# Doing the work between attention calls piece by piece inside them

## The chip, the cores and the metric

The kernel runs on one core of a Trainium2 chip. The core has a matrix engine (TensorE, PE in the profile), VectorE (DVE), ScalarE (ACT), GpSimd (POOL) and SyncE (SP), each with an instruction stream of its own that runs in program order; the streams meet only at semaphores. Transfers (DMA) are issued from the streams of SyncE, ScalarE and GpSimd. The metric is the device time of one execution in microseconds (us). Before the change the median of three runs is 1858.94 us (1858.2 to 1859.6).

## The reference

Two batch elements of 1024 tokens with 256 channels pass through four layers. `b` is the batch element, every attention has 16 heads of 16 channels, and `ctx` holds 77 context rows.

```
x0   x += attention(q = adaln(x), k, v = adaln(ctx)) @ Wp + bp            cross-attention, 77 keys
s1   x += gate * (attention(q, k, v = modulate(ln(x))) @ W + b)           self-attention, 1024 keys
x1   x += attention(q = ln(x), k, v = ln(ctx)) @ W + b                    cross-attention, 77 keys
m1   x += gate * (gelu(modulate(ln(x)) @ W1 + b1) @ W2 + b2)
w2   x += gate * (attention in windows of 128 tokens, shifted by 64)
t2   x += gate * (cross-attention over the 16 largest of 77 scores)
m2   x += gate * (silu(a) * b' @ W2 + b2),  a, b' = halves of modulate(ln(x)) @ W1
moe  x += sigmoid(...) * (three experts, weighted by a router, @ W + b)
```

The scale, shift and gate of each layer are products of silu(condition) with weights: the three modulation stages `mods`.

## The kernel before

All activations stay in the core's memory. Each layer is done for batch element 0, then 1. A call is one layer of one batch element: x0 b=0, x0 b=1, s1 b=0, and so on. `schedule` writes out one list of stages, and each engine walks the same list and does its part of each stage.

**An attention call** (`attn`) goes over 8 pairs of heads. For the exponential the row maximum is needed beforehand, so scores are formed twice. A first-pass unit (`first_pass`, L653, L661) forms scores with the queries on the partitions; VectorE takes their maxima (`maxima`, L1324, L1326); these are transposed (`turn` within attn, L673) and written by two small transfers into a spare row of q (L1817), where the second product subtracts them. A step (`scores`, L707, L701) forms the scores again with the keys on the partitions, ScalarE takes the exponential (L1041), and every second step TensorE multiplies with v (`values`, L734, L730). Self-attention has 128 steps and 128 first-pass units, the other kinds 16 steps and 16 units. `side_plan` lets the units run ahead: a call begins with 21 units (self), 6 (cross, window) or 4 (top), then each step is followed by one unit. After each pair VectorE normalizes (`normalize`, L1386 to L1395), and SyncE packs the pair's heads into `ht` by four or more transfers (`pack`, L1833). In t2 VectorE finds the 16 largest scores in several instructions per unit (`keep_top`), GpSimd and ScalarE make the weights.

**Between two calls** stand, for the call after them and the one before them:

- `norm`: layer-norm statistics on VectorE (L1272, L1277), the power on GpSimd, and the scaling on GpSimd (L1668, for "relaxed" norms) or VectorE (L1284). It stands just ahead of a call, and where it is relaxed VectorE does it after the call's first units and GpSimd under the call.
- `turn`: 16 transposes (L612), two ScalarE evacuations for each half (L989), one VectorE difference for each half (L1291); the two float16 parts of the normalized input.
- `proj`: q (and for s1, w2 also k and v), each product split in three float16 products (L518), evacuated by ScalarE (L955) and VectorE (L1250). `ckv` gives a cross call's k and v from the context, for both batch elements.
- `stack` and `stack_in`: each half of q and k is written to a DRAM scratch tensor (SyncE, L1794) and read back in another order, six transfers for each half (L391): the first half's by SyncE, the second's by ScalarE. A read-back waits until the call before has used the half for the last time.
- GpSimd sets q's spare rows to zero (L1696, L1697).
- `post`: the output product of the call before (L518), 32 matmuls in two groups, and the residual update on VectorE (`update`: one instruction, L1424, or two with a gate, L1433 and L1435).

For consecutive calls n and n+1 the list reads: attn n, turn of n+1, proj of n+1, post of n, norm of n+2, attn n+1. Post of n feeds the norm of n+2, the same batch element in the next layer.

PSUM has four slots. Within a call the scores and units take three in turn (`open_slot` with "third"), the outputs use the fourth and half of it; between calls all four are taken in turn. The exponentials lie in a ring of seven rows in `area`, where between calls also the buffers `st` and `tmp32` of proj and turn lie. Weights are fetched and split by GpSimd (`split_weights`) at marked places.

## Time and profile before

| | |
|---|---|
| median of three runs | 1858.94 us |
| the profiled execution, its own time | 1860.17 us |
| its span | 1858.4 us |
| TensorE matmuls busy | 1341.5 us (72%) |
| VectorE busy | 1253.6 us (67%) |
| ScalarE busy | 679.0 us (37%) |
| GpSimd busy | 526.3 us (28%) |

The span is what the profile covers of an execution. A busy share is a mean over stages with different limits. The granted clock of TensorE is given as a share of 2.4 GHz; it has two levels, 1.0 and 0.5, and a value between them is a mean over a stretch. A row of the windows view gives a stretch, its length, the busy time of PE, PE's weight loads (PEld), DVE, ACT and POOL with the number of instructions, the granted clock, the DMA engines' busy share and GB/s. A row of the timeline gives the start, the length from there to the end, engine, line and operation, written and read tiles, the count, and in brackets how long the engine stood idle before it and what ended that.

### The profile page before, as it was taken

The page shows a single profiled execution, that of the slowest core. Times are in us where ns is not written, and L with a number is a line of the kernel's source. Part 1 is how long each engine was busy: PE and PEld are TensorE (multiplying, and loading weights), DVE is VectorE, ACT ScalarE, POOL GpSimd, SP SyncE. Part 2 cuts the span into 40 slices and gives each one's busy share as a digit, 9 for nine tenths or more (in the row PEclk, how much of TensorE's full clock was granted, in tenths as well). Part 3 has the DMA queues.
Part 4 walks back from the last instruction along what each step waited for, and adds up shares of the span by engine and source line. Part 5 has one row for each costly group of instructions (what it writes and reads, how often), then busy time and mean ns, then how long its engine had stood idle before and what let it go on. Part 6 is the DMA issues. An engine that isn't in the chain of part 4 may idle for free. (4 is left out here: it accounts for less than half of the span.)

```text
span 1858.4 us, 25370 instructions
## 1 busy us (share of the span) xinstructions
PE 1341.5 (72%) x9073; PEld 699.1 (38%) x9073; DVE 1253.6 (67%) x3124; ACT 679.0 (37%) x820; POOL 526.3 (28%) x388
## 2 busy tenths in 40 slices
PE   2676867777677786778876664545447998999996
PEld 2432611112311113325554443323324556655565
DVE  8567388884788856675537466996997875434443
ACT  0243125666156673244423241331332211334431
POOL 6344025001030003332306452763762700000000
PEclk9765769999789997658996766556557999799998
DMA  5422601000500003311043613003003200000000
GB/s 174 117 59 53 138 10 55 7 7 9 114 4 7 7 7 84 83 34 31 1 91 80 137 31 74 1 9 71 1 10 111 80 1 12 1 1 12 12 13 12
DMA packets 57854, 81.71 MB, mean 44 GB/s; under 512 B 18557, under 2 KB 29058, under 8 KB 57474
## 3 DMA queue, kind: packets, MB, share of 16 engines
q1 hardware_dynamic: 43906, 55.09, 11.6%
q10 hardware_dynamic: 10272, 13.47, 4.1%
q0 software_dynamic: 3552, 11.54, 2.1%
q8 instruction: 73, 1.20, 0.3%
q14 instruction: 51, 0.42, 0.1%
HBM read 52.05 MB, written 17.25 MB: 37 GB/s over the span
## 5 line engine op out<-in xcount | busy, mean ns | idle before, releaser
L1041 ACT ACTIVATE area<-psum 128x1024 f32<-128x1024 f32 (+1 forms) x352 | 346.0, 1028 | 371.8 <-PE psum L707 312.9
L1324 DVE TENSOR_REDUCE mhalves<-psum 128x2 f16<-128x1024 f32 x256 | 307.0, 1224 | 37.9 <-PE psum L653 32.2
L734 PE MATMUL psum<-area,vs 128*32 128x512 f32 (+1 forms) x1408 | 232.2, 740 | 9.9 <-ACT area L1041 5.3
L707 PE MATMUL psum<-qs,ks 49*128 49x512 f16 (+1 forms) x640 | 139.4, 447 | 67.2 <-DVE mhalves L1324 25.5
L1660 POOL TENSOR_SCALAR vare<-mv 128x8 f32<-128x8 f32 x16 | 4.0, 248 | 588.5 <-DVE mv L1277 524.9
L653 PE MATMUL psum<-ks,qs 49*128 49x512 f16 x512 | 108.4, 423 | 74.1 <-ACT area L1041 49.6
L518 PE MATMUL psum<-ht,wm 128*128 128x512 f16 x576 | 133.4, 394 | 14.3 <-ACT area L1065 8.4
L695 PE MATMUL psum<-identf,vs 128*77 128x128 f32 x256 | 63.7, 428 | 99.1 <-POOL vs L1724 99.1
L707 PEld LDWEIGHTS psum<-qs,ks 49*128 49x128 f16 (+1 forms) x640 | 32.0, 104 | 260.6 <-issue 117.2
L1696 POOL MEMSET qs<- 1x4096 uint32 x10 | 35.0, 3504 | 329.0 <-PE psum L707 312.2
L1326 DVE TENSOR_REDUCE m<-psum 128x8 f16<-128x616 f32 (+1 forms) x96 | 88.2, 934 | 47.7 <-PE psum L661 46.9
L518 PE MATMUL psum<-wm,area 128*128 128x256 f16 (+1 forms) x904 | 112.8, 286 | 6.2 <-DVE area L1564 2.4
L661 PE MATMUL psum<-ks,qs 49*128 49x77 f16 (+1 forms) x1024 | 57.6, 262 | 69.3 <-ACT area L1036 22.3
L1250 DVE SCALAR_TENSOR_TENSOR area<-psum,cols,area 128x1024 f16<-128x1024 f32 (+1 forms) x34 | 37.9, 1123 | 102.7 <-ACT area L955 102.7
L518 PE MATMUL psum<-ht,wa 128*128 128x512 f16 x336 | 86.7, 423 | 27.7 <-issue 27.7
L518 PEld LDWEIGHTS psum<-wm,area 128*128 128x128 f16 (+1 forms) x904 | 95.5, 106 | 20.4 <-DVE area L1564 2.7
L518 PE MATMUL psum<-wa,ht 128*128 128x256 f32 (+1 forms) x512 | 95.3, 346 | 9.1 <-issue 5.4
L695 PEld LDWEIGHTS psum<-identf,vs 128*77 128x77 f32 x256 | 51.6, 246 | 124.4 <-POOL vs L1724 124.4
L518 PE MATMUL psum<-ks,area 128*128 128x256 f16 x672 | 82.7, 281 | 11.7 <-issue 6.7
L518 PEld LDWEIGHTS psum<-ht,wm 128*128 128x128 f16 x576 | 57.5, 101 | 88.9 <-issue 17.7
L518 PEld LDWEIGHTS psum<-wa,ht 128*128 128x128 f32 (+1 forms) x512 | 81.0, 160 | 22.7 <-issue 10.1
L1542 DVE TENSOR_TENSOR area<-onorm,area 128x512 f16<-128x512 f32 x56 | 38.8, 693 | 74.2 <-ACT area L1111 74.2
(207 smaller groups left out, 2428.9 us busy)
## 6 DMA issues: line engine op xcount, KB each, us to landing
scratch<-area SPq DMA_DIRECT2D x28, 512.0 KB, 5.3
ht<-onorm SPq DMA_DIRECT2D x288, 32.0 KB, 2.0
qs<-scratch SPq DMA_DIRECT2D x60, 128.0 KB, 4.1
qs<-scratch ACTq DMA_DIRECT2D x60, 128.0 KB, 4.4
ks<-scratch SPq DMA_DIRECT2D x24, 128.0 KB, 4.0
ks<-scratch ACTq DMA_DIRECT2D x24, 128.0 KB, 6.7
stage<-in_L_xcond_w_m_dram POOLq DMA_DIRECT2D x12, 256.0 KB, 3.4
stage<-in_L_xcond_e_w_dram POOLq DMA_DIRECT2D x12, 256.0 KB, 3.1
```

Source lines behind the costliest of these rows:

```text
L518: mm = pe.matmul(dst, lhs, rhs, start=(i == 0), stop=(i == len(pairs) - 1))
L653: mm = pe.matmul(sl[k][:, j * 512:(j + 1) * 512], qs[lo:lo + HALF, p, t * P:(t + 1) * P], ks[lo:lo + HALF, 2 * p + j, n * 512:(n + 1) * 51 ...
L661: mm = pe.matmul(sl[k][:, j * 512 + t4 * nk:j * 512 + (t4 + 1) * nk], qs[lo:lo + HALF, p, t * P:(t + 1) * P], ks[lo:lo + HALF, 2 * p + j, ...
L695: mm = pe.transpose(sl[k][0:S, lo:lo + P], src[:, j, t4, :], identf[:, :])
L707: mm = pe.matmul(sl[k][0:nk, j * 512:(j + 1) * 512], ks[lo:lo + HALF, 2 * p + j, at_:at_ + nk], qs[lo:lo + HALF, p, qh * 512:(qh + 1) * 51 ...
L734: mm = pe.matmul(o[32 * c:32 * c + 32, :], vs[0:nk, vt, 2 * p + j, :], e[qh][0:nk, j, :], start=(kt == 0), stop=(kind != "self" or kt == T ...
L1041: act.activation(pr[0:nk, n % RP, :], src[0:nk, :], ACT.Exp, scale=SCALE).then_inc(free(("s", a, b, i)), 1)
L1250: dve.scalar_tensor_tensor(out=st[:, j % 2, 1, 0:n], in0=src[:, 0:n], scalar=cols[:, col:col + 1], in1=st[:, j % 2, 0, 0:n], op0=ALU.add, ...
L1324: dve.tensor_reduce(mhalves[:, p % 2, n, :, t:t + 1], src, AX.X, ALU.max, negate=True).then_inc(free(("p1", a, b, p, u)), 1)
L1326: dve.tensor_reduce(m16[:, p % MP, :, 4 * u:4 * u + 4], src[:, :, 0:4 * nk].rearrange("p j (q s) -> p j q s", q=4), AX.X, ALU.max, negate= ...
L1542: dve.tensor_tensor(hid3[:, 1, ch, :], hid32[:, ch % 2, :], hid3[:, 0, ch, :], ALU.subtract).then_inc(sem("low"), mark("low", "moe", b, r, ...
L1696: pool.memset(v[ROWM:ROWM + 1, :], 0)
```

## The change

A table `BESIDE` says for each attention call after which of its steps which pieces run. Every engine that walks the call does its part of a step's pieces at the end of that step. In call n there stand: the output product of call n-1 (two pieces), the norm for call n+1 (statistics, then scaling), its turn (two pieces), its projections (one piece for each half of q and k, two for v), and the reading back of the first halves. The second halves are read back at the end of the call. The mods stages 1 and 2 move into x0's first and s1's first call. Around the MLP layers the stages stay between calls.

```diff
+def proj_pieces(a, b):
+    both = ATT[a]["kind"] in ("self", "win")
+    keys = [] if both or b else [("ckv", a, m) for m in range(CC)] + [("ckvv", a)]
+    return keys + [("proj", t, a, b, m) for t, m in split_order(a)] + ([("projv", a, b, g) for g in range(2)] if both else [])
+def spread(*runs):
+    out = {}
+    for first, apart, pieces in runs:
+        for n, s in enumerate(pieces):
+            out.setdefault(first + apart * n, []).append(s)
+    return out
+    cross = dict(post=2, norm=4, turn=(8, 1), proj=(10, 1), load=14)
+    self_ = dict(post=2, norm=5, turn=(20, 2), proj=(26, 4), load=72)
+    top = dict(post=1, norm=3, turn=(6, 1), proj=(8, 1), load=12)
+    def chain(t, a, b, norm, before=None):
+        runs = []
+        if before:
+            runs.append((t["post"], 1, post_pieces(*before)))
+        runs.append((t["norm"], 1, [("norm", *norm), ("scale", *norm)]))
+        runs.append((*t["turn"], turn_pieces(*norm)))
+        if a:
+            runs += [(*t["proj"], proj_pieces(a, b)), (t["load"], 1, [("in", a, b, 0)])]
+        return runs
+    early = dict(norm=1, turn=(5, 1), proj=(7, 1), load=13)
+        ("x0", 0): spread(*chain(early, "x0", 1, (0, 1)), (10, 2, [("mods", 1), ("weights", "ada2")])),
+        ("x0", 1): spread(*chain(dict(cross, load=15), "s1", 0, (1, 0), ("x0", 0))),
+        ("s1", 0): spread(*chain(self_, "s1", 1, (1, 1), ("x0", 1)), (10, 1, [("weights", "x0")]), (80, 8, [("mods", 2), ("weights", "m1")])),
+        ("s1", 1): spread(*chain(self_, "x1", 0, (2, 0), ("s1", 0))),
+        ("x1", 0): spread(*chain(cross, "x1", 1, (2, 1), ("s1", 1)), (9, 1, [("weights", "s1")])),
+        ("x1", 1): spread(*chain(cross, None, None, (3, 0), ("x1", 0))),
+        ("w2", 0): spread(*chain(early, "w2", 1, (4, 1))),
+        ("w2", 1): spread(*chain(dict(cross, load=15), "t2", 0, (5, 0), ("w2", 0))),
+        ("t2", 0): spread(*chain(top, "t2", 1, (5, 1), ("w2", 1))),
+        ("t2", 1): spread(*chain(top, None, None, (6, 0), ("t2", 0))),
+    out = [("prep",), ("norm", 0, 0), ("scale", 0, 0), ("mods", 0), *turn_pieces(0, 0), *proj_pieces("x0", 0),
+           ("in", "x0", 0, 0), ("in", "x0", 0, 1)]
+    for a in ("x0", "s1", "x1"):
+        out += [("attn", a, b) for b in range(B)]
+    out += [*post_pieces("x1", 1), ("weights", "x1"), ("norm", 3, 1), ("scale", 3, 1),
...
```

The pieces take their PSUM slot from the three that the call's scores use. On TensorE, and in the same way on ScalarE (after the step's exponential), VectorE (after the step's maxima and normalization) and SyncE (after the step's small transfers and packs):

```diff
                     side(ahead[i])
                     if qh and i > 1:
                         values(i - 3)
+                    for s in BESIDE[a, b].get(i, ()):
+                        run[s[0]](*s[1:])
...
+        def ring_of(*s):
+            return "third" if s in inside else None
```

GpSimd does a call's norm in the order of the calls (in t2 after the step's own work) and splits weights afterwards. SyncE now reads back all of q and k, and a transfer of zeros from DRAM takes the place of GpSimd's setting of q's spare rows:

```diff
-            elif t == "q":
-                eng.wait_ge(sem("qzero"), 1)
...
+            if t == "q":
+                for par in range(2):
+                    lo = 64 * par + ROWM
+                    eng.dma_start(dst_[lo:lo + 1], zrow).then_inc(sem(name), mark(name, a, b, by=16))
...
-            def proj(a, b):
-                prev = call_before(a, b)
-                if prev:
-                    filled(pool, last_reader(*prev, HP - 1))
-                else:
-                    pool.wait_ge(sem("qzero"), 1)
-                v = qs[:].rearrange("p a b -> p (a b)").bitcast(U32)
-                pool.memset(v[ROWM:ROWM + 1, :], 0)
-                pool.memset(v[64 + ROWM:64 + ROWM + 1, :], 0).then_inc(sem("mzero"), mark("mzero", a, b))
...
+                if per == 2:
+                    pack(HP - 2)
+                following = [s for s in inside if s[0] == "in" and call_before(*s[1:3]) == (a, b)]
+                for s in following:
+                    bring(*s[1:3], 1)
+                pack(HP - 1)
```

In the start-up the zeros come first on SyncE (`sp.dma_start(zrow, qs[0:1, 0:HP // 2, :])`), after VectorE has cleared them, and VectorE no longer clears all of q and k. To make room, the two heads of a pair share columns of `ks` (they lie on other partitions), v is stored with 17 columns a head instead of 32, in two buffers used in turn (matmuls still read 32 columns, into the next head), and `st` and `tmp32` get a place of their own beside `ks`, so that they no longer share memory with the exponentials:

```diff
-        ks = sb("ks", [P, H, L], F16)
-        vs = sb("vs", [P, TB, H, 32], F32)
+        kreg = sb("kreg", [P, 8192], F32)
+        vreg = sb("vreg", [P, 2 * VBUF], F32)
+        ks = kreg[:, 0:4096].bitcast(F16).rearrange("p (a n) -> p a n", a=HP)
+        st = kreg[:, 4096:6144].bitcast(F16).rearrange("p (r s n) -> p r s n", r=2, s=2)
+        tmp32 = kreg[:, 6144:8192].rearrange("p (c n) -> p c n", c=CC)
```

## Rows read from the trace of the kernel before

**Rows 1.** Windows, each from a call's first maximum to the next's.

```profile
73.60:144.60 71.00, 47.28 (x312) 19.93 (x306) 44.43 (x80) 23.89 (x23) 31.29 (x25) 0.64 0.34 96
144.60:237.40 92.80, 74.58 (x446) 41.03 (x440) 51.82 (x100) 24.95 (x24) 24.21 (x14) 0.65 0.42 89
237.40:485.40 248.00, 178.68 (x1178) 48.34 (x1176) 191.09 (x205) 134.14 (x136) 45.85 (x41) 0.92 0.12 31
485.40:719.70 234.30, 170.42 (x1130) 43.40 (x1132) 185.54 (x205) 131.76 (x136) 23.25 (x13) 0.91 0.11 22
719.70:787.20 67.50, 48.16 (x312) 20.99 (x308) 43.49 (x80) 21.89 (x22) 31.35 (x25) 0.63 0.32 73
787.20:843.10 55.90, 39.25 (x257) 16.20 (x252) 38.73 (x75) 20.38 (x20) 16.95 (x12) 0.52 0.17 34
972.50:1063.50 91.00, 58.63 (x679) 40.78 (x674) 56.16 (x84) 27.16 (x29) 54.09 (x50) 0.71 0.47 110
1063.50:1150.30 86.80, 52.05 (x623) 35.78 (x618) 56.80 (x111) 24.88 (x26) 25.93 (x17) 0.66 0.35 65
1150.30:1295.50 145.20, 70.16 (x392) 43.02 (x392) 125.68 (x833) 42.65 (x54) 85.47 (x54) 0.56 0.13 26
1295.50:1419.90 124.40, 60.69 (x321) 38.53 (x322) 112.06 (x801) 39.17 (x50) 76.57 (x50) 0.52 0.04 9
```

**Rows 2.** Windows: s1's steady stretch, x1's first call, two gaps, sum of eight gaps.

```profile
261.50:429.20 167.70, 121.66 (x860) 25.21 (x858) 148.02 (x160) 106.11 (x108) 38.84 (x39) 0.96 0.07 20
...
719.70:763.00 43.30, 31.00 (x227) 9.06 (x222) 35.02 (x71) 15.89 (x16) 30.11 (x25) 0.50 0.28 65
...
452.00:485.40 33.40, 26.44 (x134) 16.06 (x134) 14.52 (x12) 7.70 (x7) 1.69 (x1) 0.90 0.51 120
698.70:719.70 21.00, 15.33 (x86) 10.39 (x86) 11.01 (x12) 5.30 (x7) 1.73 (x1) 0.96 0.50 120
...
sum 257.30, PE 185.22 PEld 125.29 DVE 116.64 ACT 57.82 POOL 33.98; mean PE 23.15 PEld 15.66 DVE 14.58 ACT 7.23 POOL 4.25
```

**Rows 3.** Groups of instructions in 80 us of s1 (330 to 410 us).

```profile
L1324 DVE TENSOR_REDUCE mhalves<-psum 128x2 f16<-128x1024 f32 x53 | 64.2, 1226 | 8.5 <-PE psum L653 7.1
```

**Rows 4.** Timeline (start, us, engine, line, ...): s1's gap, then x1's first call.

```profile
464.82 4.91 PE L518 MATMUL psum<-ht,wa 128*128 128x512 f16 x22
...
724.27 2.70 DVE L1272 BATCH_NORM_STATS2 stats<-x 128x6 f32<-128x256 f32 x8
...
728.10 1.02 ACT L1041 ACTIVATE area<-psum 77x1024 f32<-77x1024 f32 x1 [16.54 <-PE psum L707]
...
729.93 10.48 POOL L1668 TENSOR_SCALAR xn<-x,mv,rstd 128x256 f32<-128x256 f32 x8
...
762.48 3.52 PE L612 MATMUL psum<-identf,xn 128*128 128x128 f32 x16 [1.92 <-DVE area L1391]
...
769.61 6.77 PE L518 MATMUL psum<-ht,wa 128*128 128x512 f16 x24 [3.61 <-issue]
773.89 1.11 ACT L955 ACTIVATE area<-psum,cols 128x1024 f16<-128x1024 f32 x1 [5.64 <-PE psum L518]
775.11 1.28 DVE L1250 SCALAR_TENSOR_TENSOR area<-psum,cols,area 128x1024 f16<-128x1024 f32 x1 [5.60 <-ACT area L955]
776.22 7.07 PE L518 MATMUL psum<-wa,ht 128*128 128x256 f32 x32
...
779.37 2.85 SPq L391 DMA_DIRECT2D qs<-scratch  x6
...
786.72 0.96 PE L661 MATMUL psum<-ks,qs 49*128 49x77 f16 x24 [3.42 <-DMA qs<-scratch]
```

**Rows 5.** Timeline of TensorE: the third modulation stage, columns and gate rows.

```profile
219.99 7.50 PE L518 MATMUL psum<-silc,wm 128*128 128x2 f32 x48
229.25 7.40 PE L518 MATMUL psum<-wm,area 128*128 128x256 f32 x24 [1.76 <-DVE area L1240]
```

**Rows 6.** Timeline of VectorE in the start-up.

```profile
41.34 8.04 DVE L1222 TENSOR_SCALAR modc<-modc 128x4 f32<-128x4 f32 x2
```

More of the change, by code:

```diff
@@ L156, in schedule, with in_order @@
+def in_order(sched):
+    out = []
+    for s in sched:
+        out.append(s)
+        if s[0] == "attn":
+            plan = BESIDE[s[1:]]
+            out += [piece for step in sorted(plan) for piece in plan[step]]
     return out
@@ L202, in build @@
     seen, count, ring, turn_of = {}, {}, [0], [0]
-    sched = schedule(stop)
-    stages = [s[0] for s in sched]
+    plan_beside()
+    sched = schedule()
+    flat = in_order(sched)
+    inside = [s for plan in BESIDE.values() for pieces in plan.values() for s in pieces]
     with ExitStack() as ctx:
@@ L922, in gated3, with nothing @@
                     mm.then_inc(sem(f"full{k}"), 1)
-            run = {"prep": prep, "mods": mod_stage, "ckv": ckv, "norm": lambda i, b: None, "turn": ln, "proj": proj, "attn": attn, "post": post,
+            def nothing(*_):
+                pass
+            run = {"prep": prep, "mods": mod_stage, "ckv": ckv, "ckvv": ckvv, "norm": nothing, "scale": nothing, "turn": ln, "proj": proj,
+                   "projv": projv, "in": nothing, "weights": nothing, "attn": attn, "post": post,
                    "up": lambda m, b: mlp(m, b, False),
@@ L1435, in update, with post @@
                     dve.tensor_tensor(xs, tmp, xs, ALU.add).then_inc(sem("xu"), mark("xu", s, b, r))
-            def post(a, b):
-                for g in range(2):
-                    update(a, b, g, ATT[a]["gate"])
+            def post(a, b, g):
+                update(a, b, g, ATT[a]["gate"])
             def mlp(m, b, lowering):
@@ L1585, in gated3, with nothing @@
                 dve.wait_ge(sem("xu"), at("xu", "moe", b, 2 * r + 1))
-            run = {"prep": prep, "mods": mod_stage, "ckv": ckv, "norm": ln, "turn": turn, "proj": proj, "attn": attn,
+            def nothing(*_):
+                pass
+            run = {"prep": prep, "mods": mod_stage, "ckv": ckv, "ckvv": ckvv, "norm": ln, "scale": scale, "turn": turn, "proj": proj,
+                   "projv": projv, "in": nothing, "weights": nothing, "attn": attn,
                    "post": post, "up": lambda m, b: mlp(m, b, False),
@@ L1591, in _ @@
             for s in sched:
[L1592 to L1595 removed]
+                run[s[0]](*s[1:])
         @block.gpsimd
@@ L1922, in _ @@
                 run[s[0]](*s[1:])
-            if "probs3" not in stages:
-                last = next(s for s in reversed(sched) if s[0] in ("attn", "down"))
-                for b in range(B):
-                    for r in range(2):
-                        sp.wait_ge(sem("xu"), at("xu", last[1], b, r))
-                sp.dma_start(out_v, x[:]).then_inc(sem("stored"), mark("stored", "all", by=16))
             sp.wait_ge(sem("stored"), at("stored", "all"))
```

508 lines of the change are left out of this document (226 added, 282 removed).

## The prediction, made before the changed kernel ran

> **What bounds the kernel now.** I read the page first, then cut the span with the windows view at the first score maximum of every attention call, and last read the boundaries and the steady stretch of a long call instruction by instruction. From one call's first maximum to the next the ten periods last 71.0 to 248 us [rows 1]. In the long calls, the self-attention s1, VectorE is the limit: 148.0 of 167.7 us in the steady stretch, 53 maxima of 1.23 us with only 8.5 us idle before them [rows 2, 3]. TensorE is busy 121.7 us there, the granted clock is 0.96, near the higher of its two levels (2.4 GHz) [rows 2]. Between calls lies a gap with no maximum and no exponential: 33.4 us after s1's first batch, 21.0 us after its second, and after x1's first 67.5 less 43.3, so 24.2 us; eight such gaps make 257.3 us [rows 1, 2]. There the next call's transposes, projections, and the round trip through DRAM run one behind the other [rows 4]. The short calls (x0, x1, w2) are no engine's: in x1's first, TensorE is busy 31.0 of 43.3 us at a clock of 0.50, the lower level of 1.2 GHz, and VectorE 35.0 [rows 2].
>
> The change puts the gap's work into the calls. So the question is not how long the gaps are, but how much each call grows. I count T from a call's first maximum.
>
> **What a moved piece costs in s1.** Each engine runs its pieces at the end of a step, in its own program order. At step i TensorE issues the scores, one first-pass unit, every second step the values, then the piece; VectorE takes the maximum of that same unit and then its part of the same piece. VectorE cannot pass over the piece to the next maximum, though that unit's scores are soon ready. So the limiting engine waits for TensorE and ScalarE in every piece. A q or k projection is 12 matmuls: 22 of this form take 4.91 us in full-clock time, so 2.7 us [rows 4]. Then come the 1.11 us of ScalarE's evacuation and VectorE's 1.28 us [rows 4], and about 0.4 us for the handovers (estimated from starts in rows 4: 769.61 to 773.89, 773.89 to 775.11). Hidden are the one maximum that VectorE runs meanwhile, 1.2 us, and some 0.3 us of waits that a step has anyway (8.5 us over 53 maxima is 0.16 for each, and a piece spans nearly two). Loss: 2.7 + 1.1 + 1.3 + 0.4 - 1.5 = 4.0 us.
>
> By the same rule: a v piece has the same columns and no ScalarE part, 2.7. A turn piece (8 transposes, half of 3.52 us and at a higher clock, so 1.5; two ScalarE instructions, 2.2; VectorE 1.2) is 3.8. An output-product piece is 16 of the 32 matmuls that took 7.07 us, so 3.5 us, and one VectorE instruction: 3.6, and 1.0 more in the odd step, where the values stand ahead of it. The norm is 2.70 us of statistics and about 0.7 of aggregation, 3.4 in all [rows 4]; the scaling runs on GpSimd and is hidden behind fifteen steps. For s1's first batch: 4 x 4.0 + 2 x 2.7 + 2 x 3.8 + 8.2 + 3.4 = 40.6 us. There too goes the third modulation stage: 7.50 us of column products and 7.40 us of gate rows [rows 5], with 0.8 of VectorE after them, less 1.5: 14.2. The call was 248.0 - 33.4 = 214.6 us; it becomes 269, and the next can start at once: **+21**. For the second batch: a gated product has two VectorE instructions, so 10.6; norm 3.4, turn 7.6, two q pieces 8.0, the three small context pieces 2.3 (estimate, from 128-row fp32 products of about 1 to 2 us): 32. 234.3 - 21.0 + 32 = 245: **+11**. If VectorE paid only its own instructions the two would come to -14 and -6: the lower bound of this cost. The upper one adds a full piece of 4.0 us for each of the mods' four slots, +16.
>
> **The short calls.** There the moved work is one chain: product of the call before, update, norm, scaling, turn, projection, DRAM, first pass. I follow it in x1's first batch. The first exponential stands at T+8.4 (728.10) [rows 4]; the last packs and, new, the q loads stand ahead of the maxima rows on SyncE's queue, so T+10.5. The 43.3 us of the call less these 8.4 and a tail of some 4.5 leave 30.4 us for sixteen steps, 1.9 each (an estimate), so the product at step 2 begins at T+15.5. Two pieces of 3.5 with a step between them, and a gated update: T+27. VectorE's step 4, T+30. From the start of the statistics to that of the scaling 5.7 us pass, and the scaling takes 10.5 [rows 4]: T+46. TensorE reaches the turn of step 8 at about T+38 and waits 8 us; nothing behind it can pass, neither scores nor values. Turns and evacuations: T+54. The first q piece 3.4 to 4.1, evacuation 2.6: T+61. Writing it to DRAM hides under steps 11 to 14, with the second q piece: T+70. SyncE packs, then issues eight loads at step 14; six took 7.35 us from first issue to first pass (779.37 to 786.72) [rows 4], eight about 8.2: T+79. The period was 67.5: **+11**. It was shorter because the norm and the scaling ran under the call, and only turn, projection and the trip followed it.
>
> The others by difference. x0's first batch has no product, but the second modulation stage, 9 to 12 us (two thirds of rows 5), lands in it: T+82 against 71.0, **+11**. x0's second batch carries six projection pieces at 5.5 us a step; loads wait for step 15: T+97 against 92.8, which held the third modulation stage: **+4**. x1's second batch has no projection, but its own product comes after the stalled steps: T+73 against 55.9 (843.1): **+17**. w2's first has an early norm, six pieces: T+89 against 91.0, **-2**. w2's second has VectorE do the scaling (no 10.5 us): T+86 against 86.8, **-1**. In t2 VectorE's own work, the moved part with it, is 125.7 of 145.2 us [rows 1]; a unit of top-k is some 7 us of it (a sixteenth, less the rest), under which a TensorE piece of 3.5 hides. So a period keeps the 125.7 and, I take, 11 of the 19.5 idle us: 137, **-8**. Its second batch gains the first's product, norm, scaling and turn on VectorE, 5.0 + 3.4 + 2.7 (as long as the statistics of the same eight tiles) + 2.5, and 2 of waits: **+16**, since its own product follows later.
>
> Edits at no cost in the sum: the split ones rows of k and the two v buffers (same matmul shapes); q's zero row by DMA instead of GpSimd (two more loads of six, counted above). In the start-up, GpSimd's removed memsets free two tiny VectorE instructions that took 8.04 us [rows 6]; 3.5 of it is the memset's share (estimate: its half of that stall), and the zero row's load ahead of all others gives 1.5 back: **-2**.
>
> Sum: -2 + 11 + 4 + 21 + 11 + 11 + 17 - 2 - 1 - 8 + 16 = +78. The profiled execution took 1860.2 us (span 1858.4), 1.2 above the median of 1858.9: 1937 us.
>
> The Trainium skill's page Perfetto Trace Analysis, section Optimization Strategy, says that where the most contended engine changes over time, interleaving the regimes may help. It speaks for the change, and the trace agrees that the regimes differ (VectorE is busy 148.0 of 167.7 us in s1's steady stretch, 14.5 of 33.4 in the gap behind it). The page TensorE: Matmul & The Clock Gate, part 1, says that the throttled clock is the default and activity releases it. The first short call of x1 stayed at 0.50 with TensorE busy 31.0 of 43.3 us, so I take no gain; by the page, with the pieces added, the six short calls would run faster.
>
> The foot of my own range is worked out from rows alone: at the higher level the 7.07 us of the product would lose half and the 6.77 us of the projection about a third [rows 4], together 5.8, so 6 us in each of the six short calls: 1937 - 36 = 1901, and I round down to 1895.
>
> **Rivals.** *Overlap works* (0.26): TensorE runs so far ahead that VectorE finds each piece ready, and the calls grow only by VectorE's moved work. For it: s1's TensorE has a quarter of its time free [rows 2]. Against it: a slot ring of three, and the same step number on all engines. In the eight gaps, 257.3 us, VectorE is busy 116.6 [rows 2], so up to 141 us could go; the serial chain of the short calls leaves about half of that: 1788. It decides once the calls grow by less than the 257 us that the gaps give; I forecast 257 + 80 = 337. *SyncE is the bound* (0.10): it takes the half of the loads that ScalarE issued, and at the end of a short call packs already follow each other. 5 us more in eight calls: 1977. *It cancels* (0.04): within 4 us, 0.2%, which is what a measurement here can tell.
>
> **Numbers.** My case, 0.60, spans 1895 to 1965: the higher clock in all short calls at its foot; at its head the upper bound of the s1 cost, +16, and some 12 for the short calls, whose steps are estimates. The range for all, 1800 to 1985, leaves out over half of the overlap rival and a part of SyncE's. Faster by over 0.2%: 0.26, same 0.04, slower 0.70.
>
> **What would show it.** Right: in s1's window of projection pieces (steps 26 to 46) VectorE idle, waiting for ScalarE's evacuation, and fewer maxima per us; in x1's first call one stall of some 8 us of TensorE before the transposes, released by GpSimd; call-to-call periods near 269, 245 and 79 us. Wrong: s1 periods below 235, or no stall at the transposes, since then pieces overlap; wrong too if SyncE's queue is the releaser before first passes.

## The result, and the profile after

The changed kernel took 1965.9 us in the median (1965.1 to 1966.6), the kernel before, run beside it, 1858.6: a ratio of 1.058 (95% interval 1.056 to 1.060). The forecast was 1937 and slower; the time lies in the wide range (1800 to 1985), 29 us above the number and 1 us above the head of the range of the author's own case (1965). The profiled execution has a span of 1963.3 us against 1858.4, so 104.9 us have to be found in it.

The windows view of the changed kernel, again from each call's first maximum to the next one's, in the order and with the columns of [rows 1] (start:end, length, then busy time of TensorE, weight loads, VectorE, ScalarE and GpSimd, granted clock, DMA share, GB/s). The line that starts at 917.53 is the stretch from the first update by x1's second product to w2; 1521.73 is the same update of t2.

```profile
72.35:156.60 84.25, 49.45 (x336) 24.06 (x330) 40.57 (x85) 22.25 (x22) 25.07 (x23) 0.62 0.32 82
156.60:251.36 94.76, 56.83 (x356) 27.44 (x358) 46.61 (x85) 24.59 (x24) 16.95 (x12) 0.68 0.32 62
251.36:517.49 266.13, 205.41 (x1252) 63.40 (x1248) 187.98 (x216) 135.09 (x136) 38.96 (x39) 0.87 0.18 39
517.49:758.11 240.62, 178.56 (x1138) 45.13 (x1138) 183.92 (x204) 132.56 (x136) 16.24 (x11) 0.89 0.09 19
758.11:838.64 80.53, 47.23 (x304) 21.28 (x304) 43.73 (x81) 21.64 (x22) 24.29 (x23) 0.66 0.27 59
838.64:917.53 78.89, 48.40 (x273) 23.51 (x274) 39.35 (x80) 20.36 (x20) 16.96 (x12) 0.57 0.12 26
917.53:1052.70 135.17, 110.87 (x734) 73.02 (x734) 67.19 (x102) 53.70 (x81) 19.15 (x11) 0.93 0.20 42
1052.70:1149.67 96.97, 48.48 (x648) 31.09 (x644) 53.06 (x81) 26.83 (x29) 46.73 (x48) 0.71 0.46 97
1149.67:1242.87 93.20, 50.47 (x608) 35.12 (x608) 55.54 (x92) 24.19 (x26) 7.18 (x4) 0.65 0.26 49
1242.87:1379.37 136.50, 63.91 (x400) 40.16 (x400) 125.71 (x832) 42.84 (x55) 78.88 (x52) 0.63 0.13 28
1379.37:1521.73 142.36, 63.71 (x353) 42.82 (x354) 123.39 (x832) 39.15 (x50) 78.84 (x52) 0.60 0.07 15
```

Set beside the periods before, each line answers to one term of the sum:

| | before | after | change | forecast |
|---|---|---|---|---|
| start-up | 73.6 | 72.4 | -1.2 | -2 |
| x0 first, second | 71.0, 92.8 | 84.3, 94.8 | +13.3, +2.0 | +11, +4 |
| s1 first, second | 248.0, 234.3 | 266.1, 240.6 | +18.1, +6.3 | +21, +11 |
| x1 first, second | 67.5, 55.9 | 80.5, 78.9 | +13.0, +23.0 | +11, +17 |
| m1 stretch | 129.4 | 135.2 | +5.8 | 0 |
| w2 first, second | 91.0, 86.8 | 97.0, 93.2 | +6.0, +6.4 | -2, -1 |
| t2 first, second | 145.2, 124.4 | 136.5, 142.4 | -8.7, +18.0 | -8, +16 |
| the rest | 438.5 | 441.6 | +3.1 | 0 |

No period that was forecast to grow shrank; w2's two, forecast to shrink, grew. The rest is code that the change hardly touches; over the kernels of the experiments its length ran from 435 to 442 us, so some 3 us of one execution's line are noise.

**x1's first call** came out nearly step by step. The timeline of the changed kernel there (start, us, engine, line; T is 758.11), read against [rows 4]:

```profile
769.27 5.70 PE L556 MATMUL psum<-wa,ht 128*128 128x256 f32 x16 [0.26 <-ACT area L1075]
781.39 1.23 DVE L1467 TENSOR_TENSOR x<-kreg,x 128x1024 f32<-128x1024 f32 x1
790.51 10.49 POOL L1699 TENSOR_SCALAR xn<-x,mv,cols 128x256 f32<-128x256 f32 x8
794.33 0.90 PE L652 MATMUL psum<-identf,xn 128*128 128x128 f32 x3 [0.71 <-ACT area L1075]
801.05 0.47 PE L652 MATMUL psum<-identf,xn 128*128 128x128 f32 x1 [0.85 <-POOL xn L1699]
812.22 5.28 PE L556 MATMUL psum<-ht,wa 128*128 128x512 f16 x12 [2.73 <-DVE ht L1326]
828.89 2.87 SPq L425 DMA_DIRECT2D qs<-scratch  x6
831.80 0.57 SPq L429 DMA_DIRECT2D qs<-zrow  x2
837.19 0.96 PE L701 MATMUL psum<-kreg,qs 49*128 49x77 f16 x24 [9.11 <-DMA qs<-zrow]
```

The updates end at T+24.5 (forecast 27), the scaling at T+42.9 (46), TensorE comes to the turn at T+36.2 (38). There it waits for GpSimd tile by tile: eight transposes fill 794.33 to 801.5, with five waits of 0.53 to 0.85 us (3.9 us in all) where the forecast had one of 8. The turns are through at T+54 (54), the first pass starts at T+79 (79). Some of this closeness is luck: the product began at T+11.2 (forecast 15.5) and its pieces took 5.70 and 3.72 us (3.5 each), and the turn's first subtraction took 3.08 us instead of 1.2 (last section). At the end two things hold the next call: TensorE waits for the loads of q, and VectorE for a pack, until 838.01, just ahead of its first maximum at 838.64:

```profile
838.01 0.71 DVE L1419 STREAM_TRANSPOSE onorm<-area 128x512 f32<-128x512 f32 x1 [5.67 <-DMA ht<-onorm]
```

**s1's first call, step by step.** Each of its 128 maxima after the first 21 belongs to one step, so the distance between their starts gives the price of a step (us, from the timelines of both kernels):

| steps | before | after | what the change put there |
|---|---|---|---|
| start to 0 | 27.5 | 24.5 | (the norm of before left this place) |
| 2 to 5 | 5.3 | 13.2 | output product, two pieces |
| 5 to 9 | 5.8 | 7.8 | norm |
| 20 to 26 | 9.0 | 16.3 | turn, two pieces |
| 26 to 50 | 36.1 | 59.1 | four q and k pieces, two v pieces |
| 79 to 89 | 15.0 | 30.7 | third modulation stage |

All other steps together differ by 1.1 us. The forecast had 8.2, 3.4, 7.6, 21.4 and 14.2 for the five; they cost 7.8, 2.0, 7.3, 23.0 and 15.7. What the profile did not settle is why a piece of 12 matmuls costs VectorE 4 to 5 us. The groups of instructions in steps 26 to 50 (334.6 to 393.7 us) show three waits in a ring (the groups' columns are busy us, mean ns, and idle us before them with the releaser, as in [rows 3]):

```profile
L1357 DVE TENSOR_REDUCE mhalves<-psum 128x2 f16<-128x1024 f32 x25 | 30.0, 1224 | 8.9 <-PE psum L693 8.8
L1282 DVE SCALAR_TENSOR_TENSOR kreg<-psum,cols,kreg 128x1024 f16<-128x1024 f32 x4 | 5.1, 1284 | 10.4 <-ACT kreg L1002 10.4
L747 PE MATMUL psum<-qs,kreg 49*128 49x512 f16 x50 | 10.8, 428 | 6.9 <-DVE kreg L1282 4.6 <-DVE mhalves L1357 1.9 <-ACT area L1075 0.2
```

VectorE waits 10.4 us for ScalarE's evacuations, as forecast, and 8.9 us over 25 maxima where [rows 3] had 8.5 over 53; in its two v pieces it waits 2.8 us more for TensorE. But the last line says something that the prediction had only as an argument against a rival: TensorE waits for VectorE's part of the piece, because scores, first pass and pieces share three slots.

### The profile page after: what moved, and what is told of

Its sections match the earlier page's. It is cut to its first block and busy times, and to the rows that moved or that the text cites. A ratio compares the mean times of both kernels' runs of the same rounds, so it can differ in the third digit from the quotient of the medians.

```text
span 1963.3 us, 25296 instructions
## 1 busy us (share of the span) xinstructions
PE 1344.9 (69%) x9073; PEld 698.9 (36%) x9073; DVE 1233.4 (63%) x3127; ACT 678.9 (35%) x820; POOL 447.6 (23%) x360
## 5 line engine op out<-in xcount | busy, mean ns | idle before, releaser
L776 PE MATMUL psum<-area,vreg 128*32 128x512 f32 (+1 forms) x1408 | 217.3, 694 | 9.2 <-ACT area L1075 6.4
L747 PE MATMUL psum<-qs,kreg 49*128 49x512 f16 (+1 forms) x640 | 136.1, 434 | 74.3 <-DVE mhalves L1357 24.2
L693 PE MATMUL psum<-kreg,qs 49*128 49x512 f16 x512 | 112.2, 439 | 70.9 <-ACT area L1075 33.1
L556 PE MATMUL psum<-wa,ht 128*128 128x256 f32 (+1 forms) x512 | 120.3, 400 | 39.0 <-DVE kreg L1465 22.5
L556 PE MATMUL psum<-ht,wm 128*128 128x512 f16 x576 | 129.5, 386 | 14.2 <-ACT area L1101 8.3
L701 PE MATMUL psum<-kreg,qs 49*128 49x77 f16 (+1 forms) x1024 | 55.0, 254 | 106.5 <-DMA qs<-zrow 82.5
L652 PE MATMUL psum<-identf,xn 128*128 128x128 f32 x256 | 60.2, 384 | 75.6 <-DVE xn L1320 24.1
L556 PE MATMUL psum<-wm,area 128*128 128x256 f16 x864 | 101.7, 279 | 5.7 <-DVE area L1595 2.4
L556 PE MATMUL psum<-ht,wa 128*128 128x512 f16 x336 | 89.9, 426 | 19.2 <-DVE ht L1326 13.7
L735 PE MATMUL psum<-identf,vreg 128*77 128x128 f32 x256 | 49.6, 357 | 72.1 <-POOL vreg L1743 47.0
L556 PEld LDWEIGHTS psum<-wm,area 128*128 128x128 f16 x864 | 86.2, 100 | 18.9 <-issue 3.9
L556 PE MATMUL psum<-kreg,area 128*128 128x256 f16 x672 | 83.4, 282 | 11.7 <-issue 6.7
L556 PE MATMUL psum<-ht,kreg 128*128 128x512 f16 x336 | 83.0, 383 | 0.0
```

Source lines behind the costliest of these rows:

```text
L556: mm = pe.matmul(dst, lhs, rhs, start=(i == 0), stop=(i == len(pairs) - 1))
L652: mm = pe.transpose(sl[k][:, t * P:(t + 1) * P], xn[:, t, c * P:(c + 1) * P], identf[:, :])
L693: mm = pe.matmul(sl[k][:, j * 512:(j + 1) * 512], qs[lo:lo + HALF, p, t * P:(t + 1) * P], ks[lo:lo + HALF, p, n * 512:(n + 1) * 512], star ...
L701: mm = pe.matmul(sl[k][:, j * 512 + t4 * nk:j * 512 + (t4 + 1) * nk], qs[lo:lo + HALF, p, t * P:(t + 1) * P], ks[lo:lo + HALF, p, at_:at_ ...
L735: mm = pe.transpose(sl[k][0:S, lo:lo + P], src[:, j, t4, :], identf[:, :])
L747: mm = pe.matmul(sl[k][0:nk, j * 512:(j + 1) * 512], ks[lo:lo + HALF, p, at_:at_ + nk], qs[lo:lo + HALF, p, qh * 512:(qh + 1) * 512], star ...
```

## The experiments

All edits are on the changed kernel; "1965.9" is its time. Each run was timed beside the kernel before, whose median was 1857.9, 1861.6, 1860.7 and 1862.0 us in the four sets; differences of a few us between runs of different sets are not told apart. Lengths of calls and steps are those of one profiled execution.

**A piece's TensorE time, twice.**

```diff
+                twice = 2 if ("proj", t, a, b, m) in twice_of else 1
-                for n in range(2):
+                for n in list(range(2)) * twice:
                     mm = accumulate3(sl[k][:, n * 512:(n + 1) * 512],
...
```

> TensorE issues the eight projection pieces inside the two s1 calls twice (the same products again into the same slot, so the values stay as they are); nothing else changes. If VectorE has to wait for TensorE in every piece (my case), each of the eight costs its 2.7 us again: +21.6 us over the changed kernel's 1965.9, so 1987 (1982 to 1991). If TensorE runs ahead of VectorE and its spare quarter hides the pieces, the second copy should hide as well: +0 to +8 us.

1985.0 us, +19.1, as the first case said. Steps 26 to 50 of s1's first call went from 59.1 to 71.8 us (2.1 for each of six pieces), steps 26 to 54 of its second from 54.1 to 61.0. What TensorE does in a piece isn't hidden; the rival "overlap works" falls here, for s1.

**VectorE's part one step later.**

```diff
-                    for s in BESIDE[a, b].get(i, ()):
-                        run[s[0]](*s[1:])
+                    later = ("turn", "proj", "projv", "ckv", "ckvv") if kind == "self" else ()
+                    for s in BESIDE[a, b].get(i, ()):
+                        if s[0] not in later:
+                            run[s[0]](*s[1:])
+                    for s in BESIDE[a, b].get(i - 1, ()):
+                        if s[0] in later:
+                            run[s[0]](*s[1:])
```

> Inside the two s1 calls VectorE does its part of each turn and projection piece one step later, behind the next maximum; TensorE and ScalarE keep their steps. If VectorE stands in its own order waiting for the evacuation (my case), it now has one more maximum to run in that wait: about 1.2 us back in each of 15 pieces, -12 to -18 us, 1948 to 1954. If instead the piece itself on TensorE starves VectorE (no scores are issued behind it), the next maximum is late by the same piece and little comes back: 0 to -4 us, 1962 to 1966. If pieces were hidden already: no change.

1979.6 us: 13.7 slower, which neither theory had. Steps 26 to 50 took 69.2 us. The same three groups there (334.3 to 403.5 us):

```profile
L1357 DVE TENSOR_REDUCE mhalves<-psum 128x2 f16<-128x1024 f32 x24 | 29.6, 1232 | 30.1 <-PE psum L693 29.9
L1282 DVE SCALAR_TENSOR_TENSOR kreg<-psum,cols,kreg 128x1024 f16<-128x1024 f32 x4 | 5.1, 1267 | 0.0
L747 PE MATMUL psum<-qs,kreg 49*128 49x512 f16 x50 | 11.5, 455 | 11.5 <-DVE kreg L1282 6.8 <-DVE vreg L1338 3.0 <-ACT area L1075 1.6
```

The 10.4 us for ScalarE are gone, as intended. In their place VectorE waits 30.1 us for first-pass scores, because TensorE now waits 9.8 us, not 4.6, for VectorE to give the piece's slot back. So VectorE's order alone is not the cause: letting it past took its wait away and gave nothing back. The wait goes round the ring of slots, and to shorten it at one station lengthens it at another. The granted clock was lower too, 0.80 in this stretch against 0.87 in the changed kernel, so not all of the 10.1 us that the steps grew need be the ring's.

**The pieces out of the ring.** The values' accumulator alternates between two half slots; from a few steps into a head pair the other half is idle. Here s1's q, k and v pieces are cut into halves of 512 columns and take that half slot, at steps 24 to 58.

```diff
+HALF_STEPS = [24, 26, 28, 36, 38, 40, 42, 44, 52, 54, 56, 58]
...
+            def idle_half(i):
+                return 2 + 2 * ((i // 16 + 1) % 2)
...
+                k = open_slot(pe, (t, a, b, m, n), idle_half(step_now[0]))
+                mm = accumulate3(sl[k][:, 0:512], [(hl(w, c, slice(lo, lo + P)), hl(hts[:, b], c, slice(n * 512, (n + 1) * 512))) for c in range(CC)])
```

> The q, k and v pieces inside the two s1 calls leave the ring of three slots that they share with scores and first pass: each is cut into halves of 512 columns, in the half slot that the values' accumulators leave idle, one half every second step or rarer; VectorE does its part one step later. The same arithmetic. If a piece costs because it holds a slot of the ring until VectorE is through with it (my new theory), steps 26 to 50 of s1's first call, 59.1 us against 36.1 before, lose more than half of the 23 us, and s1's second call some 6: -15 to -20 us on 1965.9, 1946 to 1951. If it costs because TensorE's own 2.7 us come ahead of the next scores (my first theory's core), halves cost the same in sum: -5 to 0, 1961 to 1966.

> As the run before, but VectorE does its part of a half in the same step. If VectorE's order is a price of its own beside the slot (it stands in each of the 16 halves for TensorE and ScalarE), this is 8 to 16 us slower than with the part one step later. If the shared slot is all, it is the same within 3 us.

1945.3 and 1941.1 us, 20.6 and 24.8 below the changed kernel. The groups of the second, with VectorE in the same step (334.5 to 375.2 us; its line numbers are shifted):

```profile
L1432 DVE TENSOR_REDUCE mhalves<-psum 128x2 f16<-128x1024 f32 x26 | 30.8, 1223 | 0.9 <-PE psum L740 0.6
L1349 DVE SCALAR_TENSOR_TENSOR kreg<-psum,cols,kreg 128x512 f16<-128x512 f32 x7 | 5.2, 748 | 4.0 <-ACT kreg L1059 4.0
L794 PE MATMUL psum<-qs,kreg 49*128 49x512 f16 x50 | 9.7, 386 | 1.6 <-DVE mhalves L1432 1.4
```

TensorE no longer waits for VectorE's part of the piece, and VectorE's wait for scores falls from 8.9 to 0.9 us. Steps 26 to 79, which hold all later halves, took 86.1 us against 102.8 after and 79.8 before: of 23.0 us, 6.3 are left, for the same arithmetic. And with halves in their own slot the order of VectorE has no price: with its part in the same step the kernel was no slower (4 us faster, where 8 to 16 slower was expected). Together with the run that set VectorE's part one step later, this shows that a piece's price in the ring is not its arithmetic alone: it holds one of three slots until three engines are through with it. But this run changes more than the slot. The pieces are also half as large and stand further apart, and the granted clock differs: in steps 26 to 50 of the kernel before, the changed kernel, the run with VectorE later and this one (columns as in [rows 1]) it was

```profile
307.60:343.70 36.10, 26.61 (x196) 5.70 (x194) 31.48 (x33) 23.71 (x25) 5.37 (x6) 1.00 0.07 19
334.60:393.70 59.10, 50.25 (x292) 14.72 (x290) 38.24 (x39) 28.41 (x29) 0.00 (x0) 0.87 0.11 39
334.30:403.50 69.20, 54.75 (x292) 15.86 (x292) 38.99 (x38) 28.15 (x29) 0.00 (x0) 0.80 0.09 33
334.50:375.20 40.70, 35.86 (x236) 9.09 (x234) 35.48 (x41) 27.76 (x32) 0.00 (x0) 1.00 0.16 56
```

No run had halves in the ring, or whole pieces in a slot of their own, so how the 16.7 us saved divide between slot, size, spacing and clock is not shown. The Trainium skill's page Perfetto Trace Analysis, section Optimization Strategy, says that gaps which repeat on the engine that should be full can mean that there are too few buffers for the next tile; the 8.9 us falling to 0.9 agree. The same section's remark that interleaving may help, weighed in the prediction, is not borne out here: s1's first call was 266.1 us with the pieces in the ring and 249.0 with the halves, the period before was 248.0, and no version ran faster than the kernel before.

**The scaling on VectorE in the short calls.**

```diff
-        relaxed = [s for s in inside if s[0] == "norm" and s[1] != 5 and s[1] != 6]
+        relaxed = [s for s in inside if s in (("norm", 1, 1), ("norm", 2, 0))]
```

> In x0, x1 and w2's first call the scaling of the norm runs on VectorE (2.7 us) instead of GpSimd (10.5 us); s1's two stay on GpSimd. If the chain norm, scaling, turn, projection sets the end of the short calls (my case), TensorE's wait at the turn (5 to 8 us in a call) goes and VectorE pays 2.7 us and a wait of about 2 us for the standard deviation: -2 to -4 us in each of five calls, 1946 to 1956. If SyncE's queue sets their end: no change, since the loads leave at the same step behind the same packs (1964 to 1968).

1949.6 us, -16.3, in the range of the chain theory. x0's calls became 2.5 and 3.0 us shorter, x1's two 2.2 and 0.9, w2's first 5.9: 14.5 in all. The turn of x1's first call in this run's timeline:

```profile
784.64 2.67 DVE L1320 TENSOR_SCALAR xn<-x,mv,cols 128x256 f32<-128x256 f32 x8 [0.98 <-POOL cols L1693]
793.52 1.97 PE L652 MATMUL psum<-identf,xn 128*128 128x128 f32 x8
```

Eight transposes in 1.97 us without a wait, where they had taken 7.2. Not all of the gain is this wait: in each of the five calls the turn's first subtraction on VectorE, 2.73 to 3.47 us in the changed kernel because it met an instruction of GpSimd (last section), took 1.23 us here, 9.4 us less in sum. The run doesn't separate the two.

**The loads earlier.**

```diff
-    cross = dict(post=2, norm=4, turn=(8, 1), proj=(10, 1), load=14)
+    cross = dict(post=2, norm=4, turn=(8, 1), proj=(10, 1), load=12)
...
-    early = dict(norm=1, turn=(5, 1), proj=(7, 1), load=13)
+    early = dict(norm=1, turn=(5, 1), proj=(7, 1), load=11)
```

> In the short and the top-k calls SyncE starts the read-back two steps earlier; all else as changed. If SyncE's queue and the loads behind it set the start of the next call (the rival that I gave 0.10), the six calls with a read-back in them gain 3 to 8 us each where packs stand ahead of the loads (w2's first most): 1930 to 1948. If the pieces' own chain sets it (my case), SyncE only waits longer for the projected half to be written, and packs behind it come later: 1960 to 1968.

1960.3 us, -5.6, with single runs from 1956.1 to 1965.2. Only w2's first call (4.8 us shorter) and t2's first (3.1) gained clearly; x0's first became 2.2 longer. In w2, where a pack is six transfers and the read-back brings k as well, SyncE's queue is late. For the other calls the run does not rule the queue out, since it changes the queue's order and not its length: in x1's first call the first pass came 3.2 us earlier (T+75.9, T being 761.57 here), but the packs that now stood behind the loads held VectorE, and the call was only 1.1 us shorter:

```profile
837.45 0.96 PE L701 MATMUL psum<-kreg,qs 49*128 49x77 f16 x24 [5.83 <-DMA qs<-zrow]
838.26 0.71 DVE L1419 STREAM_TRANSPOSE onorm<-area 128x512 f32<-128x512 f32 x1 [4.91 <-DMA ht<-onorm]
```

**Half of the change undone, by calls.** Turns, projections and read-back stand behind the call again, once in s1 alone, once in x0, x1's first and w2 alone.

```diff
+    for call in [('s1', 0), ('s1', 1)]:
+        moved = [s for step in sorted(BESIDE[call]) for s in BESIDE[call][step] if s[0] not in ('post', 'norm', 'scale', 'mods', 'weights')]
+        BEHIND[call] = moved + [("in", *s[1:3], 1) for s in moved if s[0] == "in"]
```

> In the two s1 calls the turns, projections and the read-back stand behind the call again, on all engines; product, norm and modulation stay inside. By the step table of s1 the pieces cost 30 us inside the first call and 18 inside the second; behind it they cost a gap as before, 33.4 and 21.0 us less what the product took there, some 2. If the two ways are worth the same (my case): +0 to +6 us, 1966 to 1972. If work inside overlaps with the call, its undoing costs the gaps: +20 us or more, 1986 and up.

> In x0's two calls, x1's first and w2's two the turns, projections and the read-back stand behind the call; product, norm and scaling stay inside, so that the scaling on GpSimd has the rest of the call to hide under. If the chain inside the short calls is what makes them long (my case), x0's second call loses some 10 us, x0's first 3, x1's first 5, w2's first 6 and w2's second none: -24, 1935 to 1950. If they are long because of the product and the packs, the gap comes on top: +10 us or more, 1976 and up.

1975.3 us for s1, 9.4 slower: to have this work inside s1 is worth a little even in the ring (3.5 and 6.6 us by call), far less than the gaps. 1957.0 us for the short calls, 8.9 faster, a third of what I expected. And little of that is in the calls that were edited: x0's second became 8.1 us shorter, x0's first 2.4 and w2's second 5.0 longer, x1's first (80.2) and w2's first (97.2) stayed where they were, 0.8 us less in sum; most of this execution's gain lies in the code behind t2, which this edit leaves alone (435.3 us against 441.6). So over these calls the turns and projections cost the same inside and behind; what lengthens them against before is then the product inside and what hangs on it, or the read-back.

**All calls but s1's as before.** The product goes back into the gap, where it runs during the read-back.

```diff
+            out += first + [("in", name, b, 0)] + second + [("in", name, b, 1)] + [s for s in pieces if s[0] == "projv"]
+        return out + [s for p in post for s in post_pieces(*p)] + list(rest)
...
+        ("x1", 0): spread(early(2, 1)),
...
+        ("x1", 0): behind(2, 1, "x1", [("x1", 0)]),
```

> All calls but s1's first go back to the order of the kernel before: turns, projections, read-back and then the product of the same call stand in the gap, with ScalarE issuing the second half of each read-back; the norm runs early in the call; the modulation stages stand where they stood. Only s1's first call keeps turns, projections and read-back inside, and s1's second the product and the norm. If the loss sits in the short and top-k calls and in the product inside (my case), the periods go back to those of before, s1's first becomes 266.1 - 8.1 (product) - 15.7 (modulation) = 242 and its second some 244: 1850 to 1870. If it came from the new layouts (shared key columns, two value buffers, zero row by DMA), the time stays near 1966, above 1920.

> As the run before, with the q, k and v pieces of s1's first call as halves in the idle half slot. By the step tables s1's first call becomes 249.0 - 8.1 - 15.7 = 225 us, against 248.1 before, of which 16.6 us of modulation stand in the call ahead: 1838 to 1855, below the 1858.9 of the kernel before. If the halves only moved the wait (another slot, or the DMA trip at the end of the call), it is within 5 us of the run before.

1884.2 us (ratio 1.0124, 1.0097 to 1.0150) and, with s1's halves, 1869.3 (1.0051, 1.0031 to 1.0071): both some 14 us above the top of what I expected. In the first, x1's calls were 69.5 and 59.6 us (80.5 and 78.9 in the changed kernel), w2's 85.4 and 84.1, t2's 146.3 and 126.3: with the product out, the short calls are back. The run also puts the norm at the call's start and half of the loads on ScalarE's queue, so it shows the three together; the product is the one with 7 us of TensorE in it. The new layouts don't cost the 107 us. What is lost against the kernel before sits in two places: s1's second call, 243.4 (234.3 before, and some 244 expected), where the product still stands inside; and the stretch ahead of w2, 140.6 and 141.4 (129.4 before), which I had not expected. In the first run s1's first call, 247.3, was 5 us above what I expected as well. In the stretch ahead of w2, in the second of these runs (SPq and ACTq are the issuing queues):

```profile
969.46 2.77 ACTq L476 DMA_DIRECT2D qs<-scratch  x6
972.26 0.61 ACTq L480 DMA_DIRECT2D qs<-zrow  x2
986.31 1.46 PE L777 MATMUL psum<-kreg,qs 49*128 49x128 f16 x24 [20.92 <-DMA qs<-zrow]
```

28 loads leave within 9 us on two queues, and the first scores come 14 us after the last of them. In these 14 us the DMA engines are full (the share in this row is 1.09) and no compute engine works:

```profile
972.30:986.30 14.00, 0.00 (x0) 0.00 (x0) 0.00 (x0) 0.00 (x0) 0.00 (x0) 0.50 1.09 148
```

**The loads one by one, and the product in halves.**

```diff
             def proj(t, a, b, m):
                 stack(t, a, b, m, L)
+                if m == 0 and ("in", a, b, 0) not in inside:
+                    stack_in(sp, t, a, b, 0, L)
...
-        ("s1", 1): spread((2, 1, post_pieces("s1", 0)), (5, 1, [("norm", 2, 0), ("scale", 2, 0)])),
+        ("s1", 1): spread((2, 2, [("posth", "s1", 0, g, h) for g in range(2) for h in range(2)]), (11, 1, [("norm", 2, 0), ("scale", 2, 0)])),
```

The last two lines are the second run's alone; `posth` takes the idle half slot.

> As the last run, but wherever the read-back stands behind a call SyncE loads the first half of q and of k as soon as each is written, and ScalarE's half follows behind v; in s1's first call the loads start five steps later, clear of the maxima rows. If the read-back is late because all its loads start together and share the DMA engines (they took 14 us from the last issue to the first scores in w2's first call, 972.3 to 986.3), the stretch ahead of w2's first call goes from 141.4 us back to 130 to 132, the start from 78.6 towards 74: 1850 to 1860. If the place of the zero row at the end of the queue is what counts, it stays: 1866 to 1870.

> As the run before, with the output product of s1's first call, inside its second, in four halves of 512 columns in the idle half slot at every second step instead of two pieces in the ring. Steps 2 to 9 of that call took 23.6 us against 10.9 before, 3.4 of it the norm. If the ring's slot is what the product costs, some 6 us come back: 1844 to 1854, below both kernels. If TensorE's 7.1 us of products are the price, 2 us or less.

1865.2 us, a ratio of 1.0017 (1.0001 to 1.0033): level with the kernel before, 5 us above the top of what I expected. The stretch ahead of w2 is 129.4 again, and the first half of q is now loaded on its own:

```profile
949.72 2.68 SPq L476 DMA_DIRECT2D qs<-scratch  x6
952.45 0.56 SPq L480 DMA_DIRECT2D qs<-zrow  x2
966.25 1.47 PE L777 MATMUL psum<-kreg,qs 49*128 49x128 f16 x24 [8.95 <-DMA kreg<-scratch]
```

The loads of the half that the next call needs first leave as soon as each is written, and the other half's only after the first scores. But of the 12.0 us that the stretch became shorter, 7.0 came back in w2's first call (85.0 to 92.0), into which the second half's loads now fall; the two together went from 226.4 to 221.4, and were 220.4 before the change. The Trainium skill's page Trainium Kernel Development and Optimization, section Key Constraints, says that transfers from all queues run on the same 16 DMA engines, and that several issuing engines only save issue time. The trace agrees: from the first of the 28 loads to the first scores 22.5 us pass with two queues (963.8 to 986.3, issued within 9 us), and 16.0 in the changed kernel with SyncE alone (1036.1 to 1052.1, issued within 13 us).

The product in halves didn't pay: 1868.2 us. Steps 2 to 9 fell from 22.8 to 16.9 us as expected, but steps 9 to 24 rose from 23.8 to 33.1, where the norm now stood and TensorE's clock fell (last section). No version ran faster than the kernel before.

## Why the prediction was right, and where its reason was not

**The direction, and the growth of x0's calls and x1's first**, were right, and in x1's first by the chain given. Product, norm, scaling, turn, projection and DRAM lie inside the call, TensorE stands at the turn until GpSimd is through (3.9 us of waits in the trace; with the scaling on VectorE they are gone and the call is 2.2 us shorter), and from the updates on the call followed the forecast times within 4 us, in part by luck (above). Of the signs named beforehand, VectorE's wait for evacuations, the fewer maxima and the three periods came, and the stall at the turn came in five parts and shorter. The sign against it, SyncE's queue as the releaser ahead of the first pass, is there too: 9.11 us for q's loads, as the last link of the chain has it, and the packs behind them. But turn and projection are not what lengthens x1's first call: with both behind it the call stayed at 80.2 us; with the product out as well, the norm earlier and half of the loads on another queue, it was 69.5.

**The step that failed** is "VectorE cannot pass over the piece to the next maximum" as the whole reason of s1's price. The waits that it names are there (10.4 + 2.8 of the 23.0 us), but with VectorE let past them the kernel was 13.7 us slower; with halved pieces out of the ring of three slots, VectorE stood in the same order and most of the price was gone. The slots that the prediction held only against a rival belong in the price; what size, spacing and clock add is open. The price itself was near: 23.0 us for six pieces against 21.4. q and k cost 4.75 each (19.0 for four) against 4.0; part of that is the granted clock, 0.87 in steps 26 to 50 against the full clock that I took. v cost 2.0 against 2.7. The clock was misread at the foot of the range too: the 7.07 us of the product in x1's gap were already at the granted clock 1.00 (the 6.77 us of the projection at 0.78), so there was no half to lose. Inside the short calls it went the other way: in x1's first the product took 9.4 us, its first piece at 0.64, and in its second call the one behind it 10.0, at 0.71.

```profile
776.20:783.30 7.10, 7.09 (x33) 5.89 (x31) 2.76 (x4) 1.11 (x1) 0.00 (x0) 1.00 0.59 149
```

**Two errors offset each other in s1.** I charged 3.4 us for the norm and did not credit that it had left the call's start, which fell from 27.5 to 24.5; the norm cost 2.0 where it went. Hence +18 and +6 against +21 and +11; the pieces themselves cost 1 us more than I had said in the first call and some 2 less in the second.

**The terms that were too small** make 27 of the 29 us: w2 (+6.0 and +6.4 against -2 and -1), x1's second call (+23.0 against +17), the stretch ahead of w2 (+5.8 against 0, for which the prediction gave no reason). In w2's first call the fourteen loads of the first half are issued behind twelve transfers of packs, and TensorE waits 16.3 us for them; in the stretch ahead of w2 it waits 14.7. From the first load to the first pass 15.0 and 16.0 us pass, where the prediction had 8.2 in x1 and gave no price of its own here; and ahead of w2 the kernel before had sent q's first half at 956.0, 15.8 us ahead of its first pass. That is the mechanism of the rival "SyncE is the bound", in these places; in eight calls, as I had it, it isn't shown: loads two steps earlier gave 5.6 us, and only changed what stands first in the queue. In x1's second call the last pack leaves SyncE's queue at 909.3 and TensorE waits 7.05 us for it before the product at 910.97; its first update, forecast for T+73, came at T+78.9.

Open: how much of x1's 11 us (80.5 to 69.5) is the product alone, and how much the packs and loads in SyncE's queue; whether s1's product could be hidden in the trip through DRAM, and s1's modulation stage be cut into smaller pieces, which was not tried; how a piece's price in s1 divides between slot, size, spacing and clock; nor is it settled why x0's second call is 8.1 us shorter with its projections behind it while x1's first is not.

## What to carry to other kernels

Before work is moved under a loop that looks idle, count the buffers that it takes from that loop: in s1's loop a piece's price went with the time for which it held one of three slots, over all engines that touch it; the same matmuls, halved, spaced out and in a slot of their own, cost about a quarter (6.3 of 23.0 us). Work that stands in a gap beside a round trip can be hidden already, as x1's product was [rows 4], and to move it under a short call makes it part of that call's chain. And compare a forecast part by part: here the direction and seven of the eleven terms were right within 3 us, four parts came out too small, and the reason given for one that was nearly right was wrong, which only an experiment on that reason showed.

## What was not expected of the hardware

**The clock after a short wait.** In the run with the product in halves, TensorE waited 3.25 us for a maximum while VectorE did the norm, and then its granted clock, 0.99 in the window ahead, was 0.50 for 13 us:

```profile
517.00 0.61 PE L781 MATMUL psum<-kreg,qs 49*128 49x512 f16 x2 [3.25 <-DVE mhalves L1485]
...
508.70:515.70 7.00, 3.63 (x27) 0.80 (x23) 6.83 (x21) 4.18 (x5) 0.00 (x0) 0.99 0.00 0
515.70:529.00 13.30, 11.35 (x48) 1.78 (x48) 7.64 (x10) 4.38 (x5) 12.03 (x11) 0.50 0.00 0
```

TensorE then is the limit itself (11.35 of 13.30 us busy). So a piece that stalls TensorE can cost more behind it than in its place. It need not: in the run before, with the norm at step 5, TensorE waited 2.58 us in the same way, and the granted clock was 0.93 in the window of the wait (505.1 to 513.0) and 0.90 in the next (513.0 to 524.7).

**VectorE beside GpSimd.** Five times in the changed kernel VectorE's subtraction of the turn, 1.23 us where it stands alone, met GpSimd's addition of the bias row to x and took 2.73 to 3.47 us. It ended 1.08 us after GpSimd's instruction each time; three of the five:

```profile
801.08 4.52 POOL L1716 TENSOR_TENSOR x<-x,obias 128x2048 f32<-128x2048 f32 x1
803.60 3.08 DVE L1326 TENSOR_TENSOR ht<-kreg,ht 128x1024 f16<-128x1024 f32 x1 [7.85 <-ACT kreg L1036]
...
882.52 4.52 POOL L1716 TENSOR_TENSOR x<-x,gbias 128x2048 f32<-128x2048 f32 x1
884.94 3.18 DVE L1326 TENSOR_TENSOR ht<-kreg,ht 128x1024 f16<-128x1024 f32 x1 [8.56 <-ACT kreg L1036]
...
1085.67 4.51 POOL L1716 TENSOR_TENSOR x<-x,gbias 128x2048 f32<-128x2048 f32 x1
1088.22 3.04 DVE L1326 TENSOR_TENSOR ht<-kreg,ht 128x1024 f16<-128x1024 f32 x1 [6.96 <-ACT kreg L1036]
```

GpSimd finished on time (4.51 or 4.52 us in each); it was VectorE that lost 1.5 to 2.2 us, on the chain of the turn. Not every instruction of GpSimd does this: in the kernel before, the same subtraction three times overlapped a memset of q's spare rows and took its 1.22 or 1.23 us.
